# Paged attention: scores of every second head from three fp32r products instead of one fp32 product

**Profile.** The page is one execution under the profiler, slowest core; times in us unless marked ns, Lnnn a source line. Parts: engine busy times, 40 slices in busy tenths (PEclk is TensorE's granted clock), DMA queues, the critical chain, the costliest instruction groups (busy, mean ns, idle before and its releaser), DMA issues. The chain is left out here.

```text
span 2138.8 us, 47112 instructions
## 1 busy us (share of the span) xinstructions
PE 2062.6 (96%) x14352; PEld 1799.5 (84%) x14352; DVE 1285.6 (60%) x3939; ACT 1337.5 (63%) x3346; POOL 621.8 (29%) x828
## 2 busy tenths in 40 slices
PE   7999999999979899999999999999999999997997
PEld 5888888888858798898898898898898898886775
DVE  2587877777756555555555555555555555555886
ACT  4388888888866565665666665566566566563443
POOL 0067667666641121122122122122122122110000
PEclk9999999999989999999999999999999999999998
DMA  6744443333478788888887887888887888840111
GB/s 173 192 137 127 124 113 108 104 100 104 115 209 298 248 260 253 278 260 253 278 261 253 276 259 254 278 262 252 275 265 250 273 268 252 267 138 25 50 50 35
DMA packets 344659, 426.61 MB, mean 199 GB/s; under 512 B 32049, under 2 KB 279729, under 8 KB 344562
## 3 DMA queue, kind: packets, MB, share of 16 engines
q1 hardware_dynamic: 307312, 293.08, 46.0%
q0 software_dynamic: 36288, 132.14, 18.2%
q10 hardware_dynamic: 962, 0.25, 0.1%
HBM read 370.68 MB, written 54.67 MB: 199 GB/s over the span
## 5 line engine op out<-in xcount | busy, mean ns | idle before, releaser
L978 PE MATMUL scores<-k_seq,q_seq 128*128 128x288 f32 (+1 forms) x2048 | 564.2, 398 | 17.3 <-DVE top L865 13.3
L920 ACT ACTIVATE probs_t<-cached_t 128x512 f32<-128x512 f32 x512 | 305.7, 597 | 411.4 <-PE cached_t L988 411.3
L1007 PE MATMUL outs<-probs_t,v_seq 128*128 128x128 f32 x4096 | 543.5, 276 | 0.3 <-ACT heads L955 0.3
L1007 PEld LDWEIGHTS outs<-probs_t,v_seq 128*128 128x128 f32 x4096 | 497.4, 192 | 1.8 <-ACT heads L955 0.6
L871 DVE RECIPROCAL inverse<-total 128x1 f32<-128x1 f32 x512 | 83.9, 164 | 574.7 <-PE scores L978 573.7
L978 PEld LDWEIGHTS scores<-k_seq,q_seq 128*128 128x128 f32 x2048 | 352.8, 192 | 79.2 <-DVE top L865 16.5
L912 ACT ACTIVATE probs<-scored,top 128x544 f32<-128x544 f32 x512 | 380.2, 743 | 17.1 <-DVE top L865 17.1
L865 DVE CUSTOM_DVE_ANT_0 scored<-scores,mask_rows 128x544 f32<-128x544 f32 x512 | 361.1, 705 | 0.0
L988 PE MATMUL cached_t<-ident,probs 128*128 128x128 f32 x2048 | 308.8, 273 | 0.0
L988 PEld LDWEIGHTS cached_t<-ident,probs 128*128 128x128 f32 x2048 | 255.2, 141 | 53.3 <-issue 3.3
L837 POOL COPY rows_now<-value_rows 128x4 uint32 (+1 forms) x63 | 12.7, 201 | 914.9 <-PE outs L1007 480.6
(11 more groups left out here) (163 smaller groups left out, 2418.7 us busy)
## 6 DMA issues: line engine op xcount, KB each, us to landing
k_seq<-in_k_turned SPq DMA_DIRECT2D x1024, 128.0 KB, 2.5
q_kept<-staged SPq DMA_DIRECT2D x128, 256.0 KB, 2.3
q_seq<-q_kept SPq DMA_DIRECT2D x64, 512.0 KB, 5.6
mask_rows<-mask_rows_kept SPq DMA_DIRECT2D x64, 272.0 KB, 4.6
v_seq<-in_w_turned SPq DMA_DIRECT2D x48, 256.0 KB, 3.6
v_kept<-staged SPq DMA_DIRECT2D x128, 64.0 KB, 2.3
v_seq<-in_wo_turned SPq DMA_DIRECT2D x16, 512.0 KB, 4.0
k_kept<-staged SPq DMA_DIRECT2D x32, 256.0 KB, 2.3
```

The costliest lines, as they stand in the source:

```text
L920: nc.scalar.activation(probs_t[:, unit % 2, 0:CH, :], cached_t[:, :, :], ACT.Copy).then_inc(cached_kept, 1)
L978: ins = nc.tensor.matmul(scores[:, low:high].rearrange("p (j t) -> p j t", t=PSIZE), q_seq[par][:, h, :], k_seq[par][:, first:last, h, :], ...
L1007: ins = nc.tensor.matmul(outs[:, i, quad * P:(quad + 1) * P], v_seq[par][:, c, h * D:(h + 1) * D], probs_t[:, unit % 2, c, :], start=(c == ...
```

**Old kernel.**

| what | before |
|---|---|
| profiled execution, span of its records | 2140.75 us, 2138.8 us |
| busy share PE, DVE, ACT, POOL | 96%, 60%, 63%, 29% |
| granted TensorE clock, mean | 0.988 of full speed |
| DMA busy share in the attention's slices | about 0.8 |
| scores, PE L978, busy in all | 564.2 us |
| values, PE L1007, busy in all | 543.5 us |
| copies of turned probabilities, ACT L920 | 597 ns each, 512 of them |
| exponentials, ACT L912 | 743 ns each, then 193 ns to read the sum |

**Reference program.**

```python
kc = k_cache[block_table].reshape(bsz, L, HK, D)        # L = 16 pages of 32 = 512, HK = 8, D = 128
vc = v_cache[block_table].reshape(bsz, L, HK, D)
k_all = jnp.concatenate([kc, k], axis=1)                # 544 keys
v_all = jnp.concatenate([vc, v], axis=1)
...
scores = jnp.einsum('bqhd,bkhd->bhqk', q, k_all) * SCALE
scores = jnp.where(valid[:, None, None, :], scores, -1e+30)
probs = jax.nn.softmax(scores, axis=-1)
o = jnp.einsum('bhqk,bkhd->bqhd', probs, v_all)
```

**Change tried.** For every odd unit, ScalarE copies the keys (128 x 544) and the queries (128 x 128) into fp32r tiles, two steps before the unit is scored. VectorE subtracts to get the keys' remainder and GpSimd to get the queries' remainder. TensorE then forms the score as three fp32r products (high queries with low keys, low with high, high with high), each in two column halves: six matmuls. Even units keep the fp32 product. Each of the four new tiles has one buffer. GpSimd's value loads keep their condition but stand four steps later in its program, behind the new subtraction. The tile of raw layer-two weights now lies in the space of the tile `folded_out`, and ScalarE waits once for those weights.

```diff
@@ -658,6 +658,10 @@
         v_new = keep["v_new"] + [sb(f"v_new{i}", [P, HK // OG * D]) for i in range(1, BPT)]
         scored = sb("scored", [P, 2, KEYS])
         top = sb("top", [P, SLOTS])
+        k_hi = sb("k_hi", [P, KEYS], F32R)
+        k_lo = sb("k_lo", [P, KEYS], F32R)
+        q_hi = sb("q_hi", [P, P], F32R)
+        q_lo = sb("q_lo", [P, P], F32R)
         probs = sb("probs", [P, SLOTS, KEYS])
         new_probs = sb("new_probs", [P, 2, OG, SEQ])
         total = sb("total", [P, SLOTS])
...
@@ -665,7 +669,7 @@
         probs_t = sb("probs_t", [P, 2, CH, P])
         new_probs_t = sb("new_probs_t", [P, QUADS, P])
         heads = sb("heads", [P, HK, REP, P])
-        raw = sb("raw_parts", [P, 2, WIDE])
+        raw = keep["folded"][:, BPT - 1:, :].rearrange("p t c -> p (t c)")[:, 0:2 * WIDE].rearrange("p (a c) -> p a c", a=2)
         page_i = sb("page_i", [P, BATCH * CH], I32)
         page_f = sb("page_f", [P, BATCH * CH])
         slot_i = sb("slot_i", [P, 1], I32)
...
@@ -747,6 +755,14 @@
 
             return isinstance(tile, int) and tile * UNITS + unit == 0
 
+        def is_split(unit):
+
+            return unit % 2 == 1
+
+        def split_count(tile, unit):
+
+            return tile * (UNITS // 2) + unit // 2
+
         def group_count(tile, unit):
 
             return tile * (UNITS // OG) + unit // OG
...
@@ -839,7 +855,14 @@
                     nc.gpsimd.indirect_dma_start(v_seq[par][:, c, :], None, values,
                                                  bass.IndirectOffsetOnAxis(rows_now[:, at, c:c + 1], 0)).then_inc(v_loaded[par], 16)
 
-            pipeline(pool, TILES, UNITS, [(load_values, 0)])
+            def split_queries(tile, unit):
+                if not is_split(unit):
+                    return
+                par, h, m = unit // HK % 2, unit % HK, split_count(tile, unit)
+                pool.wait_ge(q_hi_made, m + 1)
+                nc.gpsimd.tensor_tensor(q_lo[:, :], q_seq[par][:, h, :], q_hi[:, :].bitcast(F32), ALU.subtract).then_inc(q_lo_made, 1)
+
+            pipeline(pool, TILES, UNITS, [(split_queries, HK - 2), (load_values, HK // 2)])
 
         @block.vector
         def _(dve):
...
@@ -876,6 +899,15 @@
                 nc.vector.tensor_scalar(new_probs[:, unit // OG % 2, unit % OG, :], probs[:, s, CACHE:KEYS], inverse[:, s:s + 1], None, ALU.mult)
                 nc.vector.tensor_scalar(probs[:, s, 0:CACHE], probs[:, s, 0:CACHE], inverse[:, s:s + 1], None, ALU.mult).then_inc(normed, 1)
 
+            def low_keys(tile, unit):
+                if not is_split(unit):
+                    return
+                par, h = unit // HK % 2, unit % HK
+                dve.wait_ge(k_hi_made, split_count(tile, unit) + 1)
+                keys = k_seq[par][:, :, h, :]
+                nc.vector.tensor_tensor(k_lo[:, :].rearrange("p (j t) -> p j t", t=PSIZE), keys,
+                                        k_hi[:, :].bitcast(F32).rearrange("p (j t) -> p j t", t=PSIZE), ALU.subtract).then_inc(k_lo_made, 1)
+
             def scale_weights(tile, unit):
                 i = part_at(tile, unit, 4)
                 if i is None:
...
@@ -900,7 +932,7 @@
                 nc.vector.tensor_tensor(part_of(w[f"{name}_lo"], name, at), raw_part(i), part_of(w[f"{name}_hi"], name, at).bitcast(F32), ALU.subtract)\
                     .then_inc(w_lo_made, 1)
 
-            pipeline(dve, TILES, UNITS, [(await_scores, HK), (invert, HK + 1), (mask_and_max, HK), (normalise, HK + 1), (scale_weights, 0), (low_weights, 0)], peeled=2)
+            pipeline(dve, TILES, UNITS, [(await_scores, HK), (invert, HK + 1), (mask_and_max, HK), (normalise, HK + 1), (low_keys, HK - 2), (scale_weights, 0), (low_weights, 0)], peeled=2)
 
         @block.scalar
         def _(act):
...
@@ -912,6 +944,17 @@
                 nc.scalar.activation(probs[:, s, :], scored[:, unit % 2, :], ACT.Exp, bias=top[:, s:s + 1], scale=-1.0,
                                      accum_out=total[:, s:s + 1]).then_inc(exped, 1)
 
+            def high_keys(tile, unit):
+                if not is_split(unit):
+                    return
+                par, h = unit // HK % 2, unit % HK
+                if h == 1:
+                    wait(act, k_loaded[par], loads_into(tile, unit) * 16 * K_LOADS)
+
+                wait(act, scores_done, unit_count(tile, unit) - 1)
+                nc.scalar.activation(k_hi[:, :].rearrange("p (j t) -> p j t", t=PSIZE), k_seq[par][:, :, h, :], ACT.Copy).then_inc(k_hi_made, 1)
+                nc.scalar.activation(q_hi[:, :], q_seq[par][:, h, :], ACT.Copy).then_inc(q_hi_made, 1)
+
             def keep_turned(tile, unit):
                 n = unit_count(tile, unit)
 
...
@@ -923,6 +966,11 @@
                     quad = unit // OG % QUADS
                     act.wait_ge(new_turned, group_count(tile, unit) + 1)
                     nc.scalar.activation(new_probs_t[:, quad, :], new_t[:, quad, :], ACT.Copy).then_inc(new_kept, 1)
+
+            def await_parts(tile, unit):
+
+                if part_at(tile, unit, 8) == len(parts) - 1:
+                    act.wait_ge(w_lo_made, len(parts))
 
             def high_weights(tile, unit):
                 i = part_at(tile, unit, 5)
...
@@ -963,7 +1011,7 @@
                 act.wait_ge(folded_done, t + 1)
                 nc.scalar.activation(keep["folded"][:, bass.ds(t, 1), :], new_t[:, 0:1, :], ACT.Copy).then_inc(folded_kept, 1)
 
-            pipeline(act, TILES, UNITS, [(keep_folded, HK + 8), (keep_turned, HK + 3), (exponentials, HK), (high_weights, 0)] + [(keep_outs(bank), HK + 4 + bank) for bank in range(OG)],
+            pipeline(act, TILES, UNITS, [(keep_folded, HK + 8), (high_keys, HK - 2), (keep_turned, HK + 3), (exponentials, HK), (high_weights, 0), (await_parts, 0)] + [(keep_outs(bank), HK + 4 + bank) for bank in range(OG)],
                      peeled=2)
 
         @block.tensor
...
@@ -974,6 +1022,15 @@
                     wait(pe, k_loaded[par], loads_into(tile, unit) * 16 * K_LOADS)
 
                 wait(pe, masked, n)
+                if is_split(unit):
+                    m = split_count(tile, unit)
+                    pe.wait_ge(k_lo_made, m + 1)
+                    pe.wait_ge(q_lo_made, m + 1)
+                    for low, high in ((FIRST, 512), (512, LAST)):
+                        for i, (qs, ks) in enumerate(((q_hi, k_lo), (q_lo, k_hi), (q_hi, k_hi))):
+                            ins = nc.tensor.matmul(scores[:, low:high], qs[:, :], ks[:, low - FIRST:high - FIRST], start=(i == 0), stop=(i == 2))
+                    ins.then_inc(scores_done, 1)
+                    return
                 for low, high, first, last in ((FIRST, 512, 0, LEFT // PSIZE), (512, LAST, LEFT // PSIZE, NPP + 1)):
                     ins = nc.tensor.matmul(scores[:, low:high].rearrange("p (j t) -> p j t", t=PSIZE), q_seq[par][:, h, :],
                                            k_seq[par][:, first:last, h, :], start=True, stop=True)
```

More of the change, by code:

```diff
@@ L687, in attention_phase @@
         v_new_loaded = [sem(f"a_v_new_loaded{i}") for i in range(BPT)]
+        k_hi_made = sem("a_k_hi_made")
+        k_lo_made = sem("a_k_lo_made")
+        q_hi_made = sem("a_q_hi_made")
+        q_lo_made = sem("a_q_lo_made")
         scores_done = sem("a_scores_done")
```

**Effect.** The edit saved 1.3% of the run time.

The kernel with the change took 2109.16 us, median of 4 runs (2105.82 to 2111.11), beside 2137.74 us for the kernel before (4 runs, 2134.2 to 2138.63). The ratio is 0.9868, 95% interval 0.9849 to 0.9886: 28.6 us faster. The execution whose profile is shown took 2105.82 us.

The account below looks back on a forecast made before the run. The prediction took TensorE to bound the attention: 2137 - 43 (shorter scores) + 19 (ScalarE at the bank copies) + 5 (late GpSimd subtractions) = 2118 us, with 2088 to 2155 us eight times in ten.

Parts of the forecast that it names:

- The price of the three products: On TensorE, six fp32r matmuls take 0.75 us against 0.92 us for fp32, removing 0.17 us from 256 units, 43 us.
- The loss beside ScalarE's bank copies: In four steps of every 16, exponentials, mask and next score come late: 0.6 us per 16 units, 19 us lost.
- GpSimd's queue: GpSimd's subtraction queues behind four value loads, 5.3 us; score due after about 6.6 us; just fits, 5 us charged.
- The feared case: Value loads take 7.1 us; score waits 1.3 us in 64 sequences, 83 us, giving 2177 us; slower by over 0.2%: 0.26.
- VectorE's room: VectorE, busy 60%, has room for its subtraction; no time charged.

**Why the prediction was right, and where its steps were not.**

**The outcome.** The kernel went from 2137.74 to 2109.16 us, ratio 0.9868 (0.9849 to 0.9886). It is faster because TensorE, which sets the pace of the attention, gives 0.17 us less to every second score, and it gains 28.6 us and not 43 mainly because that shortening comes back as a wait in two of every eight odd units (the units scored by three products), where ScalarE's copies of the output banks hold TensorE's next product with the values or the output projection. In the loop an ordinary pair of steps, an odd unit's and the even one's behind it, went from 4.50 to 4.33 us; a pair at the bank copies stayed at 4.53 and 4.54 us. Six of eight odd units, 192 x 0.17 = 33 us, less the 4.3 us that the loop gained when the splitting work was left out, makes 28 us. That 4.3 us is from one execution of each kernel; with the splitting work kept and the fp32 score put back the loop lost 4.6 us. With the fp32 score put back and all the splitting work kept the kernel took 2139.05 us, so the gain is the products'; with no unit split and only the moved loads and weights kept it took 2136.0 us, as before.

**The price of the three products: right.** The prediction scaled fp32r matmuls of layer two to 0.75 us against 0.92 us, a gain of 0.17 us per odd score. The ordinary pair shows 0.17 us. The 0.75 us itself isn't seen: from their first start to the next stage the products take 0.84 us, and the other half of the gain is that they start 0.81 us after the values' product, where the fp32 score starts 0.89 us after it.

**The loss beside ScalarE's bank copies: right in place, wrong in mechanism, too large.** The prediction charged 0.6 us per 16 units, 19 us in all, because the new copies would make the exponentials late. (Its 2.7 us for ScalarE's work in two steps left out the reads of the sums, 2 x 193 ns; with them and the 0.96 us that the new copies took it is 4.0 of 4.33 us, so a plain pair fits all the same.) What is lost there is 2 x 0.17 us per 16 units, 11 us, and not to the new copies. With ScalarE's two copies shrunk to a column in those steps the kernel took 2110.32 us, and with the parts made only once 2106.8 us; the pair stayed at 4.54 us in both. That this term came within 8 us is luck. There was a chain with nothing to spare before the change: an even unit's fp32 score, its mask, its exponentials, the bank's copy behind them on ScalarE, and the values' product that needs the bank. It takes some 3.6 us and doesn't contain the shortened score, which runs beside it. With those copies one step earlier the pair fell to 4.34 us, and the kernel to 2100.04 us; the kernel without the three products, treated alike, took 2126.49 us and 4.50 us for the pair. The other pairs at the copies fell too, from 4.71 to 4.65 and from 8.82 to 8.44 us. The Trainium skill, "Perfetto Trace Analysis", section "Optimization Strategy", says that a kernel can have several regimes, in which the most-contended engine changes over time. The trace agrees in part: two steps in eight have another limit, under a TensorE that the profile before shows 96% busy, but that limit is a chain across TensorE, VectorE and ScalarE and not another busiest engine.

**GpSimd's queue: right, and tighter than it looked.** The prediction had the value loads end 5.3 us after they start, the remainder 0.8 us later and the score due at 6.6 us, and charged 5 us. In the loop, counted from the small copy of row numbers ahead of the loads, the loads end after 5.55 or 6.02 us (the second in the sequences whose loads meet the bank copies) and the remainder after 6.04 or 6.51 us. In the 28 sequences of the first kind between 760 and 1850 us the score begins 0.14 or 0.15 us after the remainder, at once, and its period takes 2.23 us where 2.20 would be free; twice in the loop it waits 0.9 us. The feared case, 1.3 us in each sequence, did not come. But by the trace this reserve of nothing is why the second of the two held units stayed held with the bank copies one step earlier: its score began 0.14 or 0.15 us after the remainder there too, and the pair took 4.65 us, against 4.61 us without the three products. On the kernel with the copies moved the change so brought 26.5 us, no more than the 28.6 us on the kernel as it was, where 36 had been expected. No run took the remainder away there, so this second hold is read and not tested.

**VectorE's room: right.** The prediction put no time on its subtraction; it took 894 ns on average, and fitted. The loop lost only 4.3 us to all the splitting work together, none of it in an ordinary pair: with the parts made once the pairs 9 and 10, 25 and 26, just behind the value loads, took 4.34 us each and with the splitting work 4.39 and 4.41, the pairs 15 and 16, 31 and the next 0 went from 4.44 to 4.48, and there were the two waits of 0.9 us.

**What came out even.** The predicted 2118 us was 9 us too slow: the charge of 19 us for ScalarE was some 8 us too large, and the others, the gain of 43 us and the 5 us for GpSimd, were right to a few us.

**What to carry to other kernels.**

A saving on the engine that is busy 96% of the time counts only in the steps whose chain contains it: line up the periods of the steps by their place in the loop, before and after, and look for those that didn't move. Where one engine empties a buffer only every so often, follow that chain for its own length, for in the kernel before it can hide almost exactly behind the stage that is to be shortened. Before blaming added work for a late step, take the added work away: here that left the late pairs as they were, while moving an old copy one step earlier shortened them.

**What the runs showed that was not expected.**

VectorE's and GpSimd's subtractions take longer when they meet. Timeline of the kernel after, the two side by side at 1208 us and each without the other at 1194 us (a value load runs on GpSimd there) and 1197 us:

```profile
1194.71 0.72 DVE L908 TENSOR_TENSOR k_lo<-k_seq,k_hi 128x544 fp32r<-128x544 f32 x1
...
1197.76 0.46 POOL L863 TENSOR_TENSOR q_lo<-q_seq,q_hi 128x128 fp32r<-128x128 f32 x1
...
1208.52 0.72 POOL L863 TENSOR_TENSOR q_lo<-q_seq,q_hi 128x128 fp32r<-128x128 f32 x1 [3.45 <-ACT q_hi L956]
...
1208.84 0.98 DVE L908 TENSOR_TENSOR k_lo<-k_seq,k_hi 128x544 fp32r<-128x544 f32 x1
```

Of 256 pairs, 192 overlap in time; there the keys' subtraction takes 0.95 us on average and the queries' 0.72 us, and in the other 64 they take 0.71 and 0.47 us. The Trainium skill, "SBUF — State Buffer", section "SBUF: two separate sides", says that VectorE and GpSimd share a pair of ports that one instruction holds to its end, a VectorE operation with two SBUF inputs among those that a GpSimd operation reading SBUF excludes. The trace agrees where VectorE starts first, in 19 of the 192: its subtraction keeps 0.73 us and GpSimd's takes 0.81. In the other 173 GpSimd starts first, while VectorE still normalises, and both get longer, to 0.71 and 0.98 us. GpSimd's subtraction then mostly ends 0.31 to 0.32 us after the normalising, however early it starts, and VectorE's 0.58 us after GpSimd's. That fits turns taken one behind the other, but the trace doesn't show what held GpSimd's, and no run here kept the instructions apart.
